# Leaf blocks of 64 slots instead of 128, two of them in a step on the two column halves of TensorE, and filler matmuls ahead of the loop

### What does this kernel compute?

```python
def _fff(x, node_w, node_b, w1, b1, w2, b2):
    cur = jnp.zeros((N,), jnp.int32)
    for _ in range(DEPTH):                       # DEPTH = 4
        pw = node_w[cur]
        score = jnp.einsum('nd,nd->n', xf, pw) + node_b[cur]
        cur = 2 * cur + 1 + (score >= 0).astype(jnp.int32)
    leaf = cur - N_NODES                         # one of 16 leaves
    ...
    hidden_all = jax.nn.relu(jnp.einsum('nd,ldh->lnh', xf, w1) + b1[:, None, :])   # 256 -> 64
    hidden = hidden_all * sel.T[:, :, None]
    out = jnp.einsum('lnh,lho->no', hidden, w2) + sel @ b2                         # 64 -> 256
...
q, k, v = _fff(x, ...q), _fff(x, ...k), _fff(x, ...v)
attn = jax.nn.softmax(jnp.einsum('bqd,bkd->bqk', q, k) * scale, axis=-1)
return jnp.einsum('bqk,bkd->bqd', attn, v)
```

### What was edited?

Leaves are padded to multiples of 64 slots: 54 blocks a tree, which are worked in pairs, 27 steps a tree and 81 in all. A step still loads, turns, copies and stores 128 slots. The two blocks of a step may belong to two leaves. Up runs block by block, with 64 weight columns (the column of ones is gone), into partitions 0 to 63 and 64 to 127 of the bank; relu becomes two operations, each to partitions 0 to 63 of `hid`, whose row of ones is set once; down is two matmuls of 64 slots, to the lower and the upper half of the bank's partitions. VectorE copies both leaves' first weights and the second leaf's second weights in each step. Before the loop TensorE runs 24 + 3 x 4 + 22 matmuls whose results nobody reads. There are 10 token buffers instead of 12, 3 weight buffers (of pairs) instead of 4, and 3 output buffers of 3 steps instead of 2 of 5 blocks. The turns of the queries, in the third tree, go every third step instead of every fourth.

The diff, cut to its core; left out are the renames in the loads and stores, and those in the loops' ends:

```diff
@@ -24,22 +24,24 @@
...
-B = 128
+
+B, PAIR = 64, 2
 TOKENS = TILES * ROWS
 BLOCKS = TOKENS // B + LEAVES
-CHUNK = 5
-CHUNKS = BLOCKS // CHUNK
-NBLOCKS, NCHUNKS = TREES * BLOCKS, TREES * CHUNKS
+STEPS, STEP = BLOCKS // PAIR, PAIR * B
+CHUNK = 3
+CHUNKS = STEPS // CHUNK
+NBLOCKS, NSTEPS, NCHUNKS = TREES * BLOCKS, TREES * STEPS, TREES * CHUNKS
 SLOTS_PER_TREE = BLOCKS * B
 UP_COLS = LEAF_W + 1
-UP_PACK = KD * UP_COLS + 2
+UP_PACK = KD * LEAF_W + 2
 W1_TREE, W2_TREE = LEAVES * UP_PACK, LEAVES * D
...
-DIGIT = LEAVES.bit_length() - 1
-assert LEAVES == 1 << DIGIT and LEAVES ** CHUNK < 2 ** 24
+DIGIT, DIGITS = LEAVES.bit_length() - 1, CHUNK * PAIR
+assert LEAVES == 1 << DIGIT and LEAVES ** DIGITS <= 2 ** 24
@@ -68,16 +70,17 @@
...
-XS_BUFS, W_BUFS, XT_BUFS, H_BUFS, Y_BUFS = 12, 4, 3, 3, 2
+XS_BUFS, W_BUFS, XT_BUFS, H_BUFS, Y_BUFS = 10, 3, 3, 3, 3
 PLACE = W1_TREE + W2_TREE
...
 AT_W = AT_XS + XS_BUFS * D
-AT_XT = AT_W + W_BUFS * UP_PACK
-AT_H = AT_XT + XT_BUFS * KD * B
-AT_Y = AT_H + H_BUFS * B
+AT_W2B = AT_W + -(-W_BUFS * PAIR * UP_PACK // 8) * 8
+AT_XT = AT_W2B + W_BUFS * D
+AT_H = AT_XT + XT_BUFS * KD * STEP
+AT_Y = AT_H + H_BUFS * STEP
 AT_SOFT = AT_Y + Y_BUFS * CHUNK * D
@@ -123,9 +126,10 @@
...
         w2_sb = [over(f"w2_{t}", at, [128, W2_TREE]) for t, at in enumerate((AT_Q + W1_TREE, AT_K + W1_TREE, AT_W2))]
-        w_sb = over("w", AT_W, [128, W_BUFS, UP_PACK])
-        xsT = over("xsT", AT_XT, [128, XT_BUFS, KD, B])
-        hid = over("hid", AT_H, [128, H_BUFS, B])
+        w_sb = over("w", AT_W, [128, W_BUFS, PAIR, UP_PACK])
+        w2b_sb = over("w2b", AT_W2B, [128, W_BUFS, D])
+        xsT = over("xsT", AT_XT, [128, XT_BUFS, KD, STEP])
+        hid = over("hid", AT_H, [128, H_BUFS, PAIR, B])
         y_sb = over("y", AT_Y, [128, Y_BUFS, CHUNK, D])
@@ -362,13 +367,13 @@
...
                 at = tree * CHUNKS + c
-                found.append(nc.values_load(leaf_row[0:1, at:at + 1], engines=[engine], min_val=0, max_val=LEAVES ** CHUNK - 1,
+                found.append(nc.values_load(leaf_row[0:1, at:at + 1], engines=[engine], min_val=0, max_val=LEAVES ** DIGITS - 1,
                                             skip_runtime_bounds_check_because="digits are clamped before they are summed"))
...
         def leaf_of(words, i):
-            word = words[i // CHUNK]
-            return (word >> (DIGIT * (i % CHUNK))) & (LEAVES - 1)
+            word = words[i // DIGITS]
+            return (word >> (DIGIT * (i % DIGITS))) & (LEAVES - 1)
@@ -645,11 +650,15 @@
...
                 act.wait_ge(up_done, i + 1)
+                if i == 0:
+                    act.wait_ge(ones_set, 1)
                 if i >= H_BUFS:
                     act.wait_ge(down_done, i - H_BUFS + 1)
-                bias = w_sb[0:UP_COLS, i % W_BUFS, KD * UP_COLS:KD * UP_COLS + 1]
-                nc.scalar.activation(hid[0:UP_COLS, i % H_BUFS, :], hid_ps[i % 2][0:UP_COLS, 0:B], ACT.Relu,
-                                     bias=bias).then_inc(hid_ready, 1)
+                for h in range(PAIR):
+                    rows = slice(h * LEAF_W, (h + 1) * LEAF_W)
+                    last = nc.scalar.activation(hid[0:LEAF_W, i % H_BUFS, h, :], hid_ps[i % 2][rows, 0:B], ACT.Relu,
+                                                bias=w_sb[rows, i % W_BUFS, h, KD * LEAF_W:KD * LEAF_W + 1])
+                last.then_inc(hid_ready, 1)
@@ -963,7 +972,7 @@
...
                 chunks = slice(tree * CHUNKS, (tree + 1) * CHUNKS)
-                step(nc.vector.tensor_reduce(leaf_word[:, chunks], leaf_digit[:, row].rearrange("p (c b) -> p c b", b=CHUNK),
+                step(nc.vector.tensor_reduce(leaf_word[:, chunks], leaf_digit[:, row].rearrange("p (c b) -> p c b", b=DIGITS),
                                              AX.X, ALU.add), n + 6)
@@ -974,19 +983,24 @@
...
                 nc.vector.tensor_copy(xsT[:, i % XT_BUFS, :, :].rearrange("p k b -> p (k b)"),
-                                      turned_ps[i % 2][:, 0:KD * B]).then_inc(xsT_ready, 1)
-
+                                      turned_ps[i % 2][:, 0:KD * STEP]).then_inc(xsT_ready, 1)
+
+            nc.vector.memset(hid[LEAF_W:UP_COLS, :, :, :], 1.0).then_inc(ones_set, 1)
             dve.wait_ge(leaf_ready, TREES)
...
             def stage_weights(i):
-                tree = i // BLOCKS
-                if i % BLOCKS == 0:
+                tree = i // STEPS
+                if i % STEPS == 0:
                     dve.wait_ge(w_in[tree], 32)
-                leaf = leaf_of(words, i)
                 if i >= W_BUFS:
                     dve.wait_ge(down_done, i - W_BUFS + 1)
-                nc.vector.tensor_copy(w_sb[:, i % W_BUFS, :], w1_sb[tree][:, bass.ds(leaf * UP_PACK, UP_PACK)]).then_inc(w_staged, 1)
+                leaves = [leaf_of(words, PAIR * i + h) for h in range(PAIR)]
+                for h in range(PAIR):
+                    nc.vector.tensor_copy(w_sb[:, i % W_BUFS, h, :], w1_sb[tree][:, bass.ds(leaves[h] * UP_PACK, UP_PACK)]
+                                          ).then_inc(w_staged, 1)
+                nc.vector.tensor_copy(w2b_sb[0:UP_COLS, i % W_BUFS, :], w2_sb[tree][0:UP_COLS, bass.ds(leaves[1] * D, D)]
+                                      ).then_inc(w_staged, 1)
@@ -1014,8 +1028,8 @@
...
-            for s in range(NBLOCKS + 2):
-                if s < NBLOCKS:
+            for s in range(NSTEPS + 2):
+                if s < NSTEPS:
                     stage_weights(s)
@@ -1296,33 +1310,51 @@
...
                 for k in range(KD):
-                    last = nc.tensor.transpose(turned_ps[i % 2][:, k * B:(k + 1) * B],
+                    last = nc.tensor.transpose(turned_ps[i % 2][:, k * STEP:(k + 1) * STEP],
                                                xs_sb[:, i % XS_BUFS, k * 128:(k + 1) * 128], id_sb[:, :])
...
                 pe.wait_ge(xsT_ready, i + 1)
-                pe.wait_ge(w_staged, i + 1)
+                pe.wait_ge(w_staged, 3 * i + 2)
                 if i >= 2:
...
                 for k in range(KD):
-                    last = nc.tensor.matmul(hid_ps[i % 2][0:UP_COLS, 0:B], w_sb[:, i % W_BUFS, k * UP_COLS:(k + 1) * UP_COLS],
-                                            xsT[:, i % XT_BUFS, k, :], start=(k == 0), stop=(k == KD - 1))
+                    for h in range(PAIR):
+                        last = nc.tensor.matmul(hid_ps[i % 2][h * LEAF_W:(h + 1) * LEAF_W, 0:B],
+                                                w_sb[:, i % W_BUFS, h, k * LEAF_W:(k + 1) * LEAF_W],
+                                                xsT[:, i % XT_BUFS, k, h * B:(h + 1) * B], start=(k == 0), stop=(k == KD - 1),
+                                                skip_group_check=True)
                 last.then_inc(up_done, 1)
...
+
+            def keep_running(n):
+                for _ in range(n):
+                    nc.tensor.matmul(o_ps[:, 0:KD * 128], node_sb[:, 0, :], node_sb[:, :, :].rearrange("p k n -> p (k n)"),
+                                     start=True, stop=True)
+
+            keep_running(24)
             pe.wait_ge(leaf_ready, TREES)
-            words = [word for tree in range(TREES) for word in load_leaves(pe.engine, tree)]
+            words = []
+            for tree in range(TREES):
+                words += load_leaves(pe.engine, tree)
+                keep_running(4)
+            keep_running(22)
             def down(i):
-                tree = i // BLOCKS
-                if i % BLOCKS == 0:
+                tree = i // STEPS
+                if i % STEPS == 0:
                     pe.wait_ge(w_in[tree], 32)
-                leaf = leaf_of(words, i)
+                leaf = leaf_of(words, PAIR * i)
                 pe.wait_ge(hid_ready, i + 1)
+                pe.wait_ge(w_staged, 3 * i + 3)
                 if i >= 2:
                     pe.wait_ge(y_ready, i - 1)
-                nc.tensor.matmul(down_ps[i % 2][:, 0:D], hid[0:UP_COLS, i % H_BUFS, :],
-                                 w2_sb[tree][0:UP_COLS, bass.ds(leaf * D, D)], start=True, stop=True).then_inc(down_done, 1)
+                nc.tensor.matmul(down_ps[i % 2][0:B, 0:D], hid[0:UP_COLS, i % H_BUFS, 0, :],
+                                 w2_sb[tree][0:UP_COLS, bass.ds(leaf * D, D)], start=True, stop=True, skip_group_check=True)
+                nc.tensor.matmul(down_ps[i % 2][B:STEP, 0:D], hid[0:UP_COLS, i % H_BUFS, 1, :],
+                                 w2b_sb[0:UP_COLS, i % W_BUFS, :], start=True, stop=True, skip_group_check=True
+                                 ).then_inc(down_done, 1)
@@ -1377,10 +1409,10 @@
...
-            for s in range(NBLOCKS + 2):
-                if s < NBLOCKS:
+            for s in range(NSTEPS + 2):
+                if s < NSTEPS:
                     turn_tokens(s)
-                if 1 <= s <= NBLOCKS:
+                if 1 <= s <= NSTEPS:
                     up(s - 1)
@@ -1459,9 +1491,8 @@
...
         for k in range(KD):
-            up[t, :, :, k * UP_COLS:k * UP_COLS + LEAF_W] = w1[:, k].transpose(1, 0, 2)
```

(29 more changed lines are left out.)

### What did one profiled run look like?

How to read it: one execution, slowest core, us unless ns; L and a number is a source line. 1 busy time by engine, 2 the same in 40 slices (tenths; PEclk the granted TensorE clock), 3 DMA queues, 4 the chain that set the end, 5 groups by cost and what they waited for, 6 DMA issues and landing times.

```text
span 627.3 us, 12662 instructions
## 1 busy us (share of the span) xinstructions
PE 555.9 (89%) x4711; PEld 498.3 (79%) x4711; DVE 312.1 (50%) x788; ACT 186.2 (30%) x428; POOL 201.5 (32%) x170
## 2 busy tenths in 40 slices
PE   4699999999999999999999999871049999999895
PEld 4689989899889998899989998750049888889783
DVE  4655363546454473536545554557025554545374
ACT  5232021202231122201221121110016665666561
POOL 0041011102130031101210083013777777357273
PEclk9799999999999999999999999995559999999998
DMA  9699600200001000100000000078369999989345
GB/s 333 226 371 385 226 1 1 89 2 2 1 18 72 1 1 2 45 2 1 1 1 2 2 2 1 1 237 210 97 213 293 309 308 329 308 266 321 118 140 162
DMA packets 59382, 79.98 MB, mean 128 GB/s; under 512 B 6937, under 2 KB 50313, under 8 KB 58745
## 3 DMA queue, kind: packets, MB, share of 16 engines
q1 hardware_dynamic: 52988, 64.03, 30.6%
q0 software_dynamic: 6336, 15.15, 8.4%
HBM read 41.54 MB, written 37.62 MB: 126 GB/s over the span
## 4 chain that ended last, share of the span: by engine, by line
PE 83%; POOL 4%; DVE 4%; DMA 3%; issue 3%; ACT 2%; SPq 0%; DVEq 0%; ACTq 0%; POOLq 0%
PE bank L1104 17%; PE bank L1143 10%; PE bank L1093 9%; PE bank L1062 8%; PE bank L1324 7%; PE bank L1118 7%; PE bank L1309 7%; PE bank L1131 6%; PE bank L1299 3%; POOL xs L529 3%; PE bank L1374 2%; DMA ys<-over_y 2%; PE bank L1172 2%; PE bank L1330 1%; PE bank L1354 1%
## 5 line engine op out<-in xcount | busy, mean ns | idle before, releaser
L1104 PE MATMUL bank<-sb_xT,sb_arena 128*128 128x448 f32 (+1 forms) x576 | 120.5, 355 | 2.8 <-DVE sb_v_sb L764 2.1
L1104 PEld LDWEIGHTS bank<-sb_xT,sb_arena 128*128 128x128 f32 x576 | 98.8, 189 | 12.2 <-issue 3.8
L582 ACT ACTIVATE sb_q_sb<-bank,sb_cols_sb 128x448 f32<-128x448 f32 (+1 forms) x48 | 29.0, 604 | 191.5 <-PE bank L1104 191.5
L976 DVE COPY over_xsT<-bank 128x256 f32<-128x256 f32 x105 | 44.6, 425 | 67.2 <-PE bank L1299 65.0
L773 DVE TENSOR_SCALAR sb_k_sb<-bank,sb_cols_sb 128x448 f32<-128x448 f32 (+1 forms) x48 | 31.0, 645 | 91.5 <-PE bank L1104 91.5
L529 POOL DMA_INDIRECT xs<-over_xn_all,sb_x_raw x66 | 62.8, 951 | 40.3 <-DVE sb_x_raw L958 20.5
L1143 PE MATMUL bank<-sb_arena,sb_pairT 128*112 128x256 f32 x528 | 73.8, 288 | 0.0
L1299 PE MATMUL bank<-sb_id_sb,over_xs 128*128 128x128 f32 x210 | 41.2, 278 | 35.9 <-DMA over_xs<-xs 35.9
L1093 PE MATMUL bank<-sb_arena,sb_xT 128*112 128x256 f32 x528 | 68.3, 286 | 1.4 <-DVE sb_xT L757 1.4
L1143 PEld LDWEIGHTS bank<-sb_arena,sb_pairT 128*112 128x112 f32 x528 | 64.7, 175 | 6.1 <-issue 0.4
L1093 PEld LDWEIGHTS bank<-sb_arena,sb_xT 128*112 128x112 f32 x528 | 64.7, 179 | 2.3 <-issue 1.7
(11 more groups left out here) (107 smaller groups left out, 744.1 us busy)
## 6 DMA issues: line engine op xcount, KB each, us to landing
xs<-sb_xT SPq DMA_DIRECT2D x3, 4480.0 KB, 26.2
over_xs<-xs SPq DMA_DIRECT2D x105, 128.0 KB
ys<-over_y SPq DMA_DIRECT2D x105, 128.0 KB
sb_x_raw<-x SPq DMA_DIRECT2D x11, 672.0 KB, 6.1
sb_h_all<-weights SPq DMA_DIRECT2D x9, 512.0 KB, 5.2
over_w<-w SPq DMA_DIRECT2D x3, 1056.0 KB
over_w<-w SPq DMA_DIRECT2D x3, 1040.0 KB
out<-over_out SPq DMA_DIRECT2D x5, 448.0 KB, 3.4
```

The costliest lines, as they stand in the source:

```text
L976: nc.vector.tensor_copy(xsT[:, i % XT_BUFS, :, :].rearrange("p k b -> p (k b)"), turned_ps[i % 2][:, 0:KD * B]).then_inc(xsT_ready, 1)
L1104: last = nc.tensor.matmul(bank[:, 0:nt * R], in_w(at, k, 128 * j, 128, a), xT[:, b, k, 0:nt * R], start=(n == 0), stop=(n == 5))
```

### How long did it take before?

| | |
|---|---|
| time, median of 3 runs | 630.35 us (629.17 to 631.56) |
| profiled execution | 629.57 us, its span 627.3 us |
| TensorE busy over the span | 555.9 us (89%) |
| granted clock over the span | 0.954 |
| TensorE busy, 450 to 470 us | 7.34 of 20 us, granted clock 0.56 |
| TensorE busy, 530 to 550 us | 20.0 of 20 us, granted clock 1.00 |
| DMA share, 530 to 540 us | 0.99, 323 GB/s |
| mean of one copy of turned tokens (VectorE L976) | 425 ns |
| mean of one copy of leaf weights (VectorE L989) | 238 ns |

### What did the forecast say?

TensorE's block loop was taken as the bound: 81 steps at 1.35 us are 109 us, 114 with query turns, ending 12 us earlier, plus 1 to 2 us from full clock; 617 us predicted, between 608 and 628.

### Faster or slower?

| | before | changed |
|---|---|---|
| time, median | 630.15 us (629.17 to 631.56, 4 runs) | 612.94 us (612.79 to 613.82, 4 runs) |
| profiled execution's span | 627.3 us | 610.9 us |
| granted clock over the span | 0.954 | 0.971 |

A forecast was written before the change was run, and what follows sets the result against it.

The forecast's parts named there:

- TensorE sets the pace, and the end follows the loop: Block loop and tail: TensorE bounds the stage, the span ends 38.7 us after its last down matmul, gain nearly one for one.
- GpSimd's own limit: Scatters and gathers: GpSimd's 132, at 1.25 us each from 431.2, end at 596.2 at the earliest, capping the gain at 22 us.
- The price of a step: Block loop: one step of 128 slots costs 1.3 to 1.4 us, taken as 1.35, over 81 steps.
- Down, put at 0.61 us: Down matmuls of a step: four records, 0.86 us if halves follow one another, about 0.61 with partial overlap at 0.72.
- Up, put at 0.44 to 0.56: Up matmuls of a step: same columns in eight records of half the width, 0.44 to 0.56 us.
- Transposes, taken as unchanged at 0.22: Token transposes of a step on TensorE: stay at 0.22 us.
- The six turns of queries, put at 0.78: Query turns within the block loop: six at 0.78 us, bringing 109 us of steps to 114.
- VectorE, put at 1.25 us a step: Block loop: three weight copies beside the 0.42 us token copy, about 1.25 us a step, nearly as much as TensorE.
- The filler, put at 1 to 2 us for a full-clock start: Gap before the loop: matmuls bring full clock to first steps that ran at half, gaining 1 to 2 us more.
- The filler does not delay the first tokens: Start of the loop: the gap's matmuls cause no delay, since a DMA releases the first tokens.
- The strongest way to the other side: Block loop: halves do not overlap, a step takes 1.64 us, kernel about 642 us; chance of slower by over 0.5%: 0.11.

### Why was the prediction right, and where its steps were off?

**The main cause.** The block loop, in which TensorE is busy for over 97% of the time in both kernels and which everything behind it waits for, went from 126.0 to 107.8 us, because 81 steps took the place of 105 blocks, and a step of two half-blocks cost 1.20 us where a block had cost 1.09: 97.2 us in place of 114.5, which is 17.3 of the 18.2 us. It costs so little only under two conditions, each worth more than the gain of 17 us. The two column halves run at the same time: with both down matmuls put on one half, a step took 1.61 us and the kernel 640.9 us (before 630.2, changed 612.9). And the loop is entered at full clock: without the filler, the matmuls ahead of the loop whose results nobody reads, the granted clock stayed at 0.50 for the whole loop, a step took 2.10 us and the kernel 681.9 us, 8.4% slower than before.

**TensorE sets the pace, and the end follows the loop.** I said that a shorter loop is gained nearly one for one, since the span ends 38.7 us behind the last down matmul, with the gathers of v between. Right: the tail came to 39.4 us. GpSimd's own limit, at most 22 us of gain, was not reached; it still waits 6.2 us for the last stores ahead of the gathers of v.

**The price of a step.** I took 1.35 us; it was 1.20. Three terms were off. Down, put at 0.61 us for an overlap in part, measured 0.43 to 0.45: 256-column records on the two halves overlap in full, starting 0.01 us apart, and the attention matmuls that I scaled from, with 112 columns, were a poor measure. Up, put at 0.44 to 0.56, measured 0.38, and it overlaps too: on one half the same eight records took 0.61 us. Transposes, taken as unchanged at 0.22, measured 0.37, since the full-width weight load behind the half-width matmuls comes only when those are nearly done; behind full-width matmuls in the same loop they take 0.22. The six turns of queries, put at 0.78, measured 0.93, with 0.38 us of idle time ahead of their first load. The Trainium skill, page "TensorE: Matmul & The Clock Gate", section "Part 3: Packing small matmuls — row/col tiling", says that matmuls in different tiles of the array, among them tiles in different column groups, run concurrently; the trace agrees, in the pairs that start 0.01 us apart. The same section of the Trainium skill says in one place that a weight load overlaps with running matmuls only when its row group differs, and in another that a load into a background weight buffer is also pulled ahead. The traces show both: 0.39 us of idle time ahead of the full-width load behind half-width matmuls, and full-width loads hidden behind full-width matmuls (transposes 0.22 us). What decides between them no run here shows.

**VectorE, put at 1.25 us a step, nearly as much as TensorE.** The times of its four copies do add up to 1.23 us, but in the profile they overlap, so that it was busy for 83.4 of the loop's 107.8 us, 1.03 us a step. And it did not set the step: with 248 of the 256 columns of one copy taken away, some 9 us of its work, the kernel took 612.2 us, 0.8 us less. Between 81 steps of 1.20 us, 97.2 us, and the loop's 107.8 lie six query turns of 0.93 us, 5.6 in all, and 5.0 us of other losses. Some of these are VectorE's: its copy of the turned tokens held TensorE's weight loads up in 50 places for 12.0 us in total, and with the other copy cut these waits fell to 4.6 us and the last down matmul ended 1.5 us earlier. Where the rest went is not shown.

**The filler, put at 1 to 2 us for a full-clock start.** This step failed, by a factor of over 30. It looked at the kernel before, whose loop enters at half clock and raises it within 6 us, and took it that the new loop would do so too. The new loop does not: without the filler it was busy for 178.4 of 178.6 us at 0.50. So the filler was worth 69 us to it, and nothing to the kernel before (ratio 0.9998 with the filler alone), where it ended 3.4 us ahead of the first tokens and the loop began at half clock all the same. The total was right because in the changed kernel the filler lasted until the first tokens; I had not seen what hung on it, and that is luck. The Trainium skill, page "TensorE: Matmul & The Clock Gate", section "Why this matters for your kernels", advises to keep TensorE continuously busy in order to have the full clock. Here a loop at 20.0 busy us out of 20 did not get it. The measurement decides: what the profile calls busy is not enough.

**The filler does not delay the first tokens.** Off by about 1 us: the filler ends at 463.8 us, and TensorE would have had its tokens at about 462.7, as in the kernel before (461.3 to 463.1 in the three paired kernels without filler).

**The strongest way to the other side** was a kernel of 642 us in which the halves do not overlap. It was real in size: with down alone not overlapping, 640.9 us were measured. But the heavier risk was the clock, with 681.9 us, and it was not named. The 617 us forecast came from a step priced too high by 0.15 us, some 12 us over the loop, against about 6 us that it left out: the 5.0 us of other losses and 0.9 us of longer query turns.

**What stays open.** Why this loop cannot raise the clock. It is not the overlap of down: with down on one half and no filler the clock stayed at 0.50 and the kernel took 750.4 us. With up on one half and no filler the clock rose some 9 us into the loop, and the kernel took 628.5 us (in one run, as the 750.4). At half clock the weight loads pause 0.76 us ahead of the transposes in both, so the pause by itself is not the cause either. What in the overlapped up matmuls holds the clock was not isolated; moving up also shifted the two down matmuls against each other. Nor was the smaller padding run by itself, without pairs, or the new buffer counts.

### What carries over to other kernels?

Putting two half-width matmuls on the two column halves can make them nearly free of each other: here two took 0.43 us and not 0.86 where 256 columns are streamed, and eight short ones 0.38 and not 0.61. Price the neighbours too, since the next full-width weight load is no longer hidden (0.15 us a step here). Before changing the shapes in a TensorE-bound loop, ask whether the new loop still raises the clock by itself, and try it once with the clock at half: a loop that is shorter at full clock cost this kernel 11% more when the clock never came. If it has to be handed a full clock, let the filler last until the first matmul of the loop: in the kernel before, filler that ended 3.4 us earlier was worth nothing, while a pause of 1.75 us within the changed kernel's filler left the clock at 1.00.

### What did the runs show of the hardware that was not expected?

- The granted clock can stay at 0.50 for 178 us while the profile shows TensorE busy without a break, and stays at 1.00 in the same loop if it enters at 1.00.
- Fp32 records on the two column halves (65 rows, 64 weight columns, 256 columns streamed) overlap fully: two matmuls in 0.43 us, 0.86 on one half.
- Full-width transposes take 0.37 us behind half-width matmuls and 0.22 us behind full-width ones, in the same loop.
- Eight records of 64 columns take 0.38 us on alternating halves and 0.61 us on one half, where their share of a 128-column matmul's time would be 0.44: short records on one half cost more than their columns.
- Behind the loop the clock fell to 0.50 between 572 and 578 us, and the first turn of keys and first scores took 1.74 and 3.32 us instead of 0.97 and 1.82 before. It cost the kernel nothing that shows: the span ends 9.3 us behind the last gather of v in both kernels.
